# A two-layer block of attentions and experts, rebuilt: fp32 down products with tokens on the partitions, and selections grouped ahead of the distances

### What does this kernel compute?

```python
x = layernorm(x + L0_attn(x))      # gated linear attention, causal
x = layernorm(x + L0_ffn(x))       # 8 experts of 128x128, the best 2 weighed
x = layernorm(x + L1_attn(x))      # 16 heads of 8 lanes, weights by distance
x = layernorm(x + L1_ffn(x))       # 8 experts, 352 hidden lanes, the best 2 weighed

# L0_attn: k = elu(k * sigmoid(xn @ w_gate + b_gate)) + 1, q = elu(q) + 1
#   out = (causal(q k^T) v) / (sum_d q * cumsum(k) + 1e-6) @ w_proj + b_proj
# L1_attn
sq = q2 + k2^T - 2.0 * einsum('bhqd,bhkd->bhqk', Q, K)
W = (1e-4 + sqrt(maximum(sq, 0))) ** -2
W = W / (1e-4 + sum(W, -1))
O = G * (W @ V);  return X + O @ W_out^T + b_out
# L1_ffn
h = silu(einsum('td,ehd->teh', x, W1)) * einsum('td,ehd->teh', x, W3)
y = einsum('te,ted->td', cw, einsum('teh,edh->ted', h, W2))
```

### What was edited?

- Last stage: 22 units of 128 lanes (the last 96 lanes of three experts share a unit with a piece of the fourth). The down product is plain fp32 with h as the stationary side, so tokens lie on the partitions; a share is then a column for each partition, and VectorE does the weighing and the adding in one instruction for each expert and tile. The casts and remainders of h, the trip of the shares through DRAM and GpSimd's weighing are gone. Down products come 2 units behind instead of 4. The weights' rounding is cut in 11 pieces: 2 on ScalarE, 2 on VectorE, 7 on GpSimd, which makes all remainders.
- Second attention: all selection products are made at once, high parts first, the norms' last, and distances are made and clipped in pairs of heads over two banks; ScalarE clips the second pair and takes its root first.
- First attention: w_v and w_proj are multiplied first, so that the values need one product; biases come in as products with a row of ones; the deviations' inverses come from ScalarE's root and VectorE's reciprocal instead of GpSimd's power.
- Loads: the identity and the causal mask are made on the chip, several small loads are joined, and the order of the loads is another.

```diff
@@ second attention, TensorE
-            select(0)
-            select(1)
-            pe.wait_ge(s["x2"], 1)
-            distances(0)
-            select(2)
-            distances(1)
-            select(3)
-            distances(2)
-            distances(3)
+            for side in range(2):
+                pe.wait_ge(s["keys_high" if side else "lanes_high"], 1)
+                for g in range(GROUPS):
+                    group = slice(g * SLOT, (g + 1) * SLOT)
+                    mm(slots_of(g, side), sel_lanes[group, side, 0, :], lanes_high[group, side, :],
+                       start=g == 0 or side == 0, stop=False)
...
+            pe.wait_ge(s["norms"], 1)
+            for g in range(GROUPS):
+                for side in range(2):
+                    mm(slots_of(g, side), sel_norms[:, side * GROUPS + g, :], norms[:], start=False,
+                       stop=g == 0 or side == 1).then_inc(s["slots_p"], 1)
...
+            for pair in range(PAIRS):
...
+                distances(pair)
@@ second attention, ScalarE
-            place(0)
-            place(1)
-            for head in CLIP_ACT:
-                clip(head)
-            place(2)
-            roots(0)
-            place(3)
-            roots(1)
-            roots(2)
-            roots(3)
+            act.wait_ge(s["d_p"], 2)
+            nc.scalar.activation(w[:, 2:4, :], d_pairs[1], ACT.Relu, scale=-2.0).then_inc(s["u_act"], 1)
+            act.wait_ge(s["u_act"], 1)
+            for i in (1, 0, *range(2, PAIRS)):
+                root(i)
@@ second attention, VectorE
-                    nc.vector.tensor_scalar(w[:, head, :], d_banks[head % 4][:], -2.0, 0.0, ALU.mult, ALU.max
-                                            ).then_inc(s["u"], 1)
+                nc.vector.tensor_scalar(w[:, 2 * i:2 * i + 2, :], d_pairs[i % 4], -2.0, 0.0, ALU.mult, ALU.max
+                                        ).then_inc(s["u"], 1)
@@ ScalarE, between the last z and the second layernorm
-            round_weights(HIGHS_ACT[:1])
@@ last stage, TensorE
-                    if v < SPLIT:
-                        pe.wait_ge(s["h_low"], v + 1)
-                        start, stop = (ch == 0, ch == NCH - 1) if v < FIRST else (v == FIRST, v == SPLIT - 1)
-                        three(down_of(e), D, n, (moe_high[0:n, lanes], moe_low[0:n, lanes]),
-                              (h_high[v % RING], h_low[v % RING]), start, stop).then_inc(s["down_p"], 1)
-                        continue
...
+                    pe.wait_ge(s["h"], v + 1)
+                    for e, _, at, n in parts_of(v):
+                        if v == FIRST_OF[e] and e >= 4:
+                            pe.wait_ge(s["y"], TILES * (e - 3))
+                        for t in range(TILES):
+                            last = mm(y_of(e, t), h[v % RING][at:at + n, t * P:(t + 1) * P],
+                                      down_raw[at:at + n, v * D:(v + 1) * D], start=v == FIRST_OF[e] and t == 0,
+                                      stop=v == LAST_OF[e] and t == TILES - 1)
+                    last.then_inc(s["down_p"], 1)
@@ last stage, VectorE
+            def weigh(e):
+                dve.wait_ge(s["down_p"], LAST_OF[e] + 1)
+                for t in range(TILES):
+                    if e:
+                        dve.wait_ge(s["y"], TILES * (DONE.index(e) - 1) + t + 1)
+                    nc.vector.scalar_tensor_tensor(y[:, t, :], y_of(e, t), cw[:, t, e:e + 1], y[:, t, :] if e else x3[:, t, :],
+                                                   ALU.mult, ALU.add).then_inc(s["y"], 1)
...
-                    nc.vector.tensor_tensor(h_low[v % RING][0:n, :], h[v % RING][0:n, :], h_high[v % RING][0:n, :].bitcast(F32),
-                                            ALU.subtract).then_inc(s["h_low"], 1)
@@ last stage, SyncE
-            sp.wait_ge(s["cwT"], 1)
-            sp.dma_start(shares_dram.rearrange("e t p -> (e t) p"), cwT[:]).then_inc(s["shares"], 16)
-            sp.wait_ge(s["shares"], 16)
```

More of the change, by code:

```diff
@@ L29, with parts_of, gate_of, up_of @@
 GROUPS = HEADS // PER_GROUP
+PAIRS = HEADS // 2
 HID = 352
[L31 to L38, removed]
-REST = HID % P
[L40 to L59, removed]
+GATHER = 4
+UNITS = E * HID // P
+TURN = UNITS // 2
+REST = HID % P
+PART = P - REST
+PIECES = UNITS // 2
+def parts_of(u):
+    turn, j = divmod(u, TURN)
+    last = GATHER * turn + GATHER - 1
+    if j >= 3 * (GATHER - 1):
+        return [(last, (j - 3 * (GATHER - 1)) * P, 0, P)]
+    k, ch = divmod(j, 3)
+    if ch < 2:
+        return [(GATHER * turn + k, ch * P, 0, P)]
+    return [(GATHER * turn + k, 2 * P, 0, REST), (last, 2 * P + k * PART, REST, PART)]
+FIRST_OF, LAST_OF = ({e: f(u for u in range(UNITS) if any(p[0] == e for p in parts_of(u))) for e in range(E)}
+                     for f in (min, max))
+def gate_of(u):
+    return slice(2 * u * P, (2 * u + 1) * P)
+def up_of(u):
+    return slice((2 * u + 1) * P, (2 * u + 2) * P)
 def columns_of_piece(piece):
-    return slice(columns_of(piece * NCH)[0].start, columns_of(min(piece * NCH + NCH, UNITS) - 1)[2].stop)
+    return slice(piece * 4 * P, (piece + 1) * 4 * P)
 LN_EPS = 1e-5
@@ L89, in build @@
         sb = lambda name, shape, dt=F32: c.enter_context(nc.sbuf_tensor("sb_" + name, shape, dt))
[L90 to L100, removed]
@@ new lines, in build @@
+        psum = c.enter_context(nc.psum_tensor("bank", [P, 8, 512], F32))
+        bank = [psum[:, i, :] for i in range(8)]
+        names = """in_x in_gqk in_bgqk in_vp consts in_rows in_router in_exp0 in_front in_lanes in_norms
+            in_bqk in_gu0 in_gu1 in_gu2 in_gu3 in_down idle_high set stats0 std0 rstd0 xn
+            xnT_p xnT k_p gate_p q_p th kg kr q_exp qr k_exp feats ones w_vp_p w_vp b_v vp_p vp attn_p attn_dve attn_act
+            ctx_p den xb r1 stats1 std1 rstd1 x1 x1T_p x1T logits0_p logits0 y_p chain0 shifted0 exp0 picked0 coef0
+            z_dve z_one z_act r2_p r2 stats2 std2 std3 rstd2 rstd3 xc x2 x2T_p x2T q2_p k2_p selections squares lanes_high keys_high
+            lanes_low norms_p norms_high norms slots_p vg_p values gates slots_act slots_dve d_p u u_act dist logd
+            w product inverse halves w_pool w_dve avT_p avT av_p rden1 o0 o oT_p oT out_p xb0 xb1 stats4 std4 rstd4 x3
+            x3T_p x_high x_low x3T logits1_p logits1 chain1 shifted1 exp1 picked1 cw w_high_act w_high_dve w_high_pool w_low
+            gu_p silu h down_p y stats5 std5 rstd5 stored result""".split()
@@ L187, in build @@
         logits_bank, y_banks, r2_banks = bank[5], bank[1:5], bank[5:7]
[L188 to L193, removed]
+        qk_banks, norms_bank, vg_bank = bank[0:2], bank[2], bank[0]
+        d_pairs = [psum[:, i:i + 2, :] for i in (0, 4, 2, 6)]
+        first_slots, slot_banks = (bank[4], bank[5]), {1: bank[6], 2: bank[7], 3: bank[3]}
@@ L200, in build, with slots_of, y_of @@
         ORDER = (0, 1, 3, 2)
[L202 to L210, removed]
+        def slots_of(g, side):
+            return first_slots[side][:, 0:SEQ] if g == 0 else slot_banks[g][:, side * SEQ:(side + 1) * SEQ]
+        def y_of(e, t):
+            return down_banks[e % 4][:, t * D:(t + 1) * D]
@@ L300, in load @@
                 sp.dma_start(to, dram[name]).then_inc(s[sem], 16)
-            sp.dma_start(x[:], dram["x"].rearrange("(t p) d -> p t d", p=P)).then_inc(s["in_x"], 16)
-            load(consts[:], "consts", "in_consts")
-            load(w_proj[:], "w_proj", "in_proj")
+            load(first[:], "first", "in_x")
+            load(w_vp_raw[:], "w_vp", "in_vp")
+            load(rows[:], "rows", "in_rows")
             load(w_router[:], "w_router", "in_router")
+            load(w_exp0[:], "w_exp0", "in_exp0")
@@ L334, in _ @@
+            load(down_raw[:], "w_down", "in_down")
             for t in range(TILES):
@@ L340, in _ @@
         def _(pool):
-            pool.memset(minus_half[:], -0.5).then_inc(s["set"], 1)
+            pool.memset(ones_row[:], 1.0).then_inc(s["ones"], 1)
+            pool.memset(eps_row[:, 0:D], 0.0).then_inc(s["ones"], 1)
+            pool.memset(eps_row[:, D:D + 1], DEN_EPS).then_inc(s["ones"], 1)
+            pool.memset(unit[:], 1.0).then_inc(s["consts"], 1)
+            pool.wait_ge(s["consts"], 1)
+            pool.affine_select(ident, unit[:], pattern=[[1, P]], compare_op=ALU.is_equal, fill=0.0, base=0,
+                               channel_multiplier=-1).then_inc(s["consts"], 1)
+            pool.affine_select(causal, unit[:], pattern=[[1, P]], compare_op=ALU.is_ge, fill=0.0, base=0,
+                               channel_multiplier=-1).then_inc(s["consts"], 1)
             pool.memset(eps[:], SHEP_EPS).then_inc(s["set"], 1)
@@ L396, in _ @@
                                    ).then_inc(s["w_low"], 1)
-            for u in BY_POOL:
-                if u % NCH == 0:
-                    pool.wait_ge(s[f"share{u // NCH // 2}"], 16)
-                if u == FIRST + NCH - 1:
-                    pool.wait_ge(s["mixed"], 2 * 16)
```

(90 more changed lines are left out.)

519 lines of the change are left out of this document (186 added, 333 removed).

### What did one profiled run look like?

How to read it: one execution, slowest core, us unless ns; L and a number is a source line. 1 busy time by engine, 2 the same in 40 slices (tenths; PEclk the granted TensorE clock), 3 DMA queues, 4 the chain that set the end, 5 groups by cost and what they waited for, 6 DMA issues and landing times.

```text
span 113.1 us, 1727 instructions; the slowest of 8 cores (105.2 to 113.1 us)
## 1 busy us (share of the span) xinstructions
PE 95.4 (84%) x596; PEld 81.3 (72%) x596; DVE 76.5 (68%) x206; ACT 63.6 (56%) x110; POOL 44.4 (39%) x44
## 2 busy tenths in 40 slices
PE   4869969997799989999998189975999946998950
PEld 4759956695366667999744089964999946997950
DVE  3506465978614789999988863789955406689952
ACT  2217601699526999999999285372426513436510
POOL 2214020001999900589401970799000031845500
PEclk9999999999965555579999976998568885568888
DMA  1899999960000000000000000000000987000001
GB/s 48 160 285 263 390 323 315 349 245 3 0 0 0 0 0 9 0 0 0 0 0 0 0 6 0 0 0 0 0 9 0 70 202 234 7 0 0 0 6 46
DMA packets 3782, 8.40 MB, mean 74 GB/s; under 512 B 685, under 2 KB 2077, under 8 KB 3390
## 3 DMA queue, kind: packets, MB, share of 16 engines
q1 hardware_dynamic: 3342, 7.76, 23.7%
q10 hardware_dynamic: 432, 0.54, 2.4%
HBM read 8.15 MB, written 0.14 MB: 73 GB/s over the span
## 4 chain that ended last, share of the span: by engine, by line
PE 63%; DVE 14%; issue 7%; ACT 6%; DMA 5%; POOL 3%; DVEq 0%; SPq 0%; POOLq 0%
PE bank L890 15%; PE bank L1092 6%; PE bank L1094 5%; PE bank L1093 5%; DMA sb_consts<-consts 5%; PE bank L1002 4%; PE bank L1044 4%; DVE sb_h_low L858 3%; PE bank L991 3%; PE bank L947 3%; DVE sb_o L790 2%; PE bank L988 2%; POOL sb_silu L405 2%; PE bank L1136 2%; PE bank L893 2%
## 5 line engine op out<-in xcount | busy, mean ns | idle before, releaser
L890 PE MATMUL bank<-sb_idle_high 128*128 128x256 f32 x164 | 27.7, 329 | 1.5 <-DVE sb_idle_high L585 1.5
L890 PEld LDWEIGHTS bank<-sb_idle_high 128*128 128x128 f32 x164 | 25.3, 232 | 2.2 <-DVE sb_idle_high L585 1.5
L395 POOL TENSOR_TENSOR sb_moe_low<-sb_moe_raw,sb_moe_high 128x1088 fp32r<-128x1088 f32 (+2 forms) x8 | 19.7, 2483 | 6.8 <-ACT sb_moe_high L464 6.8
L563 ACT ACTIVATE sb_silu<-bank 128x256 f32<-128x256 f32 (+1 forms) x23 | 8.8, 383 | 14.2 <-PE bank L1094 12.9
L858 DVE TENSOR_TENSOR sb_h_low<-sb_h,sb_h_high 128x256 fp32r<-128x256 f32 (+1 forms) x19 | 13.2, 692 | 4.0 <-ACT sb_h_high L571 4.0
L1092 PE MATMUL bank<-sb_x_high,sb_moe_high 128*128 128x256 f32 (+1 forms) x44 | 14.4, 326 | 0.0
L1094 PE MATMUL bank<-sb_x_high,sb_moe_low 128*128 128x256 f32 (+1 forms) x44 | 14.2, 324 | 0.0
L1093 PE MATMUL bank<-sb_x_low,sb_moe_high 128*128 128x256 f32 (+1 forms) x44 | 14.2, 323 | 0.0
L850 DVE TENSOR_TENSOR sb_h<-bank,sb_silu 128x256 f32<-128x256 f32 (+1 forms) x23 | 9.5, 415 | 6.4 <-POOL sb_silu L405 3.8
L733 DVE TENSOR_SCALAR sb_w<-bank 128x512 f32<-128x512 f32 x14 | 8.6, 682 | 4.5 <-PE bank L1002 4.5
L1092 PE MATMUL bank<-sb_h_high,sb_moe_high 128*128 128x256 f32 (+1 forms) x19 | 7.3, 385 | 4.9 <-DVE sb_h_low L858 4.9
(11 more groups left out here) (210 smaller groups left out, 188.1 us busy)
## 6 DMA issues: line engine op xcount, KB each, us to landing
sb_moe_raw<-w_moe SPq DMA_DIRECT2D x2, 1088.0 KB, 11.7
sb_moe_raw<-w_moe SPq DMA_DIRECT2D x1, 1152.0 KB, 15.6
sb_share<-shares SPq DMA_DIRECT2D x4, 256.0 KB, 7.9
sb_moe_raw<-w_moe SPq DMA_DIRECT2D x1, 960.0 KB, 17.6
sb_w_exp<-w_exp SPq DMA_DIRECT2D x1, 512.0 KB, 8.7
sb_share_mixed<-shares SPq DMA_DIRECT2D x1, 288.0 KB, 8.0
sb_rows<-rows ACTq DMA_DIRECT2D x1, 264.0 KB, 6.3
sb_sel_norms_raw<-sel_norms SPq DMA_DIRECT2D x1, 260.0 KB
```

The lines of the kernel that those rows point to most:

```text
L395: pool.tensor_tensor(moe_low[:, lanes], moe_raw[:, lanes], moe_high[:, lanes].bitcast(F32), ALU.subtract).then_inc(s["w_low"], 1)
L563: nc.scalar.activation(silu[u % RING][0:n, :], gu_banks[u % 4][0:n, 0:SEQ], ACT.Silu).then_inc(s["silu"], 1)
L890: mm(bank[at][:, 0:SEQ], idle_high[:, 0:P], idle_high[:], start=True, stop=True)
```

### What were the times without the change?

| | |
|---|---|
| median of 3 runs | 113.66 us (112.87 to 115.01) |
| span of the profiled execution, slowest core (core 6) | 113.1 us; its cores took 105.2 to 113.1 us |
| busy in it | TensorE 95.4, weight loads 81.3, VectorE 76.5, ScalarE 63.6, GpSimd 44.4 us |
| mean granted TensorE clock | 0.819 on core 6, 0.919 on core 4 (105.2 us) |
| chain that ended last | TensorE 63%, VectorE 14%, issue 7%, ScalarE 6%, DMA 5%, GpSimd 3% |

### What was predicted before the run?

The prediction took the slowest core's expert stage, paced by TensorE and what feeds it, as the bound. From 113.7 us it took 3 us there and 4 us ahead of it: 106.7, say 107 us, range 102 to 112.5.

### Faster or slower?

Faster: a run takes 6.9% less time than it did.

The changed kernel takes 107.34 us (median of 6 runs, 105.91 to 108.85) against 114.25 us (6 runs, 112.87 to 115.01) for the kernel before on the same chips: ratio 0.931, 95% interval 0.923 to 0.939. It is faster by 6.9% (by the medians alone 6.0%).

A forecast was written before the change was run, and what follows sets the result against it.

The forecast's parts named there:

- the last stage has 26.5 us of TensorE's work at full clock: Expert stage: 126 rounded products, 56 fp32 down products and one fp32 unit take 35 us instead of 38, giving 3 us.
- what the change removes is waiting: Expert stage: removes the shares' DRAM trip (3.7 us at one place), casts and remainders of h, and weighing on GpSimd.
- 1.0 us from the rounding between ScalarE's last z and the table load: Ahead of the expert stage: weight rounding between ScalarE's last z and the table load goes, giving 1.0 us.
- 2 us from selections made while the norms are made: Between norms and first distances (30.63 to 33.88 us): selection products now mostly run while norms are made, giving 2 us.
- 1 us from the identity made on the chip, the folded value product and the earlier layernorm: Ahead of the expert stage: folded value product, identity made on the chip and earlier first layernorm together give 1 us.
- the tail loses nearly as much as it wins: Kernel's end: gains and losses nearly cancel, since the last expert is weighed behind the last product.
- The rival, TensorE held near 0.6 of full clock and 116 us: Expert stage: without gaps TensorE is held near 0.6 clock, 26.5 us become 44, kernel takes 116 us; slower 0.05.

### Why was the prediction right, and where its steps were wrong?

The forecast was 107 us, faster, in a range of 102 to 112.5; measured were 107.34 against 114.25. The sum was right and the direction too, but its terms were not: the stage won more than it was given, the first attention lost where it was to win, and that these made up for each other is luck.

**Main cause: h goes to TensorE as it is.** The down products in plain fp32 need neither the cast of h on ScalarE nor its remainder (h less its rounded part) on VectorE (0.41 and 0.69 us a unit, one behind the other, ahead of each of 19 down products). With that alone in the kernel before, features still on the partitions and the shares still spread through DRAM, it took 107.9 us against 114.8 (ratio 0.942, 0.935 to 0.949), and its last stage 29.3 us instead of 35.4, with 1.65 to 2.3 us of waits of TensorE in it, by core, instead of 4.5 to 6.9. With the three rounded products kept and only the work on h left out (on other data than the reference's), the stage took 30.4 us. The whole new last stage put into the kernel before gave 105.5 us against 114.8 (0.921). So this part explains all of the measured gain (0.931) and more; the regrouped attention alone gave 110.5 us (0.951), and the late start took about as much back on the slowest core.

**Step: the last stage has 26.5 us of TensorE's work at full clock, runs at a mean clock of 0.78 with 1 us of stalls, and takes 35 us.** Both halves were mis-sized. The work is more: 30.8 us, since rounded products follow each other at 0.117 us and not 0.107, and plain down products take 0.22 us in full units and 0.27 in split ones (with 0.31 for the product behind), not 0.215. And the clock loss was taken over from before, and did not come: the granted clock was 1.00 through the stage on all 8 cores, and TensorE waited for nothing, not even the forecast's 1 us. The stage won 4.7 us on the middle core, 7.7 against the slowest core of before, and not 3.

How much of that is clock can be read from before itself. Three of its cores kept 1.0 through the stage and took 34.9, 32.8 and 33.7 us; the five others, with stretches at 0.5 or 0.8125, took 34.9 to 38.5. Against the 29.3 us with plain products in place, 3.5 to 5.6 us are work and waits for h, and the clock comes on top with up to some 4 or 5 us, by core (an estimate from these figures).

**Step: what the change removes is waiting, first of all the trip of the shares through DRAM, with 3.7 us seen at one place.** The gaps were real, and GpSimd's weighing (it multiplies the shares into silu) stood behind the trip: TensorE waited 1.1 to 3.8 us, by core, between 20 and 25 us into the stage. But the trip was late because of the work on h. In the kernel before, the shares left for DRAM 11.8 to 12.4 us after the first gate product, and the write took 2.9 to 3.3 us. With plain down products and the trip left in, they left 9.9 us after it, the write took 1.3 to 1.4 us, and TensorE lost 0.4 and 0.6 us on two cores and nothing on six, although GpSimd still waited for the DMA on some. Why the write was quicker stays open: with the work on h left out and the rounded products kept, the shares left as early, the write took 2.6 to 3.5 us, and on five cores TensorE waited 0.5 to 2.6 us more. The forecast had a price for the trip alone, and named the work on h without one.

**Step: 1.0 us from the rounding between ScalarE's last z and the table load.** Nothing of it arrived. From the first router product to the first sum of squares it is 10.92 us before and 11.13 after (core 3). The table load did begin 1.0 us earlier, 5.3 us behind the router product instead of 6.3, but then ScalarE stood idle for 0.8 us until VectorE's statistics were there.

**Step: 2 us from selections made while the norms are made.** Right in mechanism: from the first sum of squares to the first distance it is 4.5 to 5.5 us before, by core, and 3.1 on five cores, 4.4 on three, after. It was too small as a sum for the attention, because the clipping in pairs and fewer copies on ScalarE let its roots come closer together. The chain of core 3 of the changed kernel:

```profile
31.44 0.52 PE bank L893 x2
...
31.98 0.38 ACT sb_slots L433
32.37 1.47 ACT sb_slots L436 x3
33.84 0.93 ACT sb_w L447
...
34.78 6.75 ACT sb_w L444 x7
```

ScalarE clips the second pair at 33.84 us (L447) and then roots without a gap (L444), ending its roots at 42.5 us where it ended them at 46.5 before. With the new second attention alone put into the kernel before, the weighing products came 4.1 us earlier.

**Step: 1 us from the identity made on the chip, the folded value product and the earlier layernorm.** It went the other way. The tokens' normalised form was ready at 4.9 to 5.6 us, but bias products of one row and idle products stood ahead of the transposes, which began at 7.6 to 9.6 us and not, as before, at 5.5 to 6.9. The first q with k product came up to 15.8 us instead of up to 13.4. With those products moved behind the transposes the changed kernel took 104.1 us.

**What was not foreseen at all:** 3.5 us between the attention's last weighing products and the first gate product, 10.1 us before and 6.6 after. A GpSimd remainder of 1152 columns (the low part of rounded weights) had held VectorE's last product for 2.2 to 2.4 us, where it takes 0.23. TensorE stood idle for it, on all 8 cores the granted clock then read 0.50 for 3.4 to 6.8 us, and the 16 idle products behind took 2.7 to 3.4 us by core instead of 1.9. Both are gone with the new last stage alone, where no remainder lies there.

**Step: the tail loses nearly as much as it wins.** That was judged rightly: from the last down product to the end it is 4.5 us before and 4.7 after. Of the 4.5 us, 0.44 are products that turn the sums back; they are counted in the 35.4 us of the stage, so the tail behind the stage is 4.0 us before and 4.7 after.

The rival, TensorE held near 0.6 of full clock and 116 us, did not come: the granted clock was 1.00 through the stage.

The sum on the middle core: the first gate product 6 us earlier and a stage of 4.7 us less make 10.7 us, of which the tail takes 0.7; the middle span fell from 110.7 to 100.2 us. On the slowest core of each profile it fell from 113.1 to 106.8 us only. That core is 2.5 us behind the middle before and 6.6 after: it starts 3.6 us late and loses 3 us more in the second attention.

### What carries over to other kernels?

At full clock, three rounded products are cheaper than one plain fp32 product on TensorE (0.35 against 0.43 us for 256 columns), but not when the parts have to be made on the way: count the cast and the remainder on the other engines before counting TensorE's time. Weights, whose parts can be made in idle time, are another case, as long as the remainders are short and lie where VectorE has nothing urgent (here one of 2.6 us held a product of 0.23 us for 2.4). And what stands in TensorE's queue ahead of the first real product is worth a look on every core, since the slowest one sets the time.

### What did the runs show of the hardware?

In the changed kernel the products of three cores take twice as long up to 11 to 14 us: the three bias products 2.92 against 1.56 us, six idle products 1.65 against 0.98, although the rows read a granted clock of 1.00 on late and early cores alike (the first line is core 3, an early one, the second core 2, a late one):

```profile
8.00:10.00 2.00, 2.00 (x15) 1.87 (x14) 0.29 (x1) 1.04 (x3) 0.70 (x1) 1.00 1.01 326
8.00:10.00 2.00, 2.00 (x9) 1.81 (x9) 0.00 (x0) 0.00 (x0) 0.64 (x1) 1.00 0.96 283
```

That 1.00 is no reading of the clock. The traces hold their first record of it at 11.1, 13.7 and 13.5 us on the three late cores and at 5.3 to 5.9 on the others, and on every core idle products follow each other at 0.21 us ahead of that record and at 0.12 behind it, as they do elsewhere at 0.50 and at 1.00. So the late cores stay at the half level (1.2 of 2.4 GHz) for longer, though TensorE was busy for 3.00 of 3.00 us on them from 6 to 9 us as from 9 to 12. Which cores are late changes between kernels with the same start: 0, 2 and 5 in the kernel before, 0 and 1 with the last stage alone changed, 5 and 7 with plain down products in place. What makes a core late stays open.

In the second attention the granted clock stands at 0.50 while TensorE is busy throughout, as in the kernel before on core 3:

```profile
33.00:39.00 6.00, 6.00 (x30) 4.10 (x29) 2.74 (x5) 3.99 (x9) 6.00 (x3) 0.50 0.00 0
```

It stays there for 13.7 or 17.1 us on all 8 cores; with the regrouped attention alone for 6.8 us on 7 of 8.

One plain fp32 product of 256 columns takes 0.43 us against 0.117 for a rounded one, 3.7 times. The Trainium skill, "FP8 and Floating Point Precision", section "TensorE Precision Notes", says that true fp32 takes four passes through the array; the trace agrees with 3.7.

What TensorE did before the clock fell in the last stage is the same each time. In all traces of this case it falls there 17 times from above to 0.50: on 5 cores of the kernel before (one of them twice), on 5 with the regrouped attention alone, and on 6 with the rounded products kept and the work on h left out. Each time TensorE had stood idle in one piece for 1.7 to 3.8 us, up to 2.6 us before the fall or around it. Where it had no wait of over 0.2 us in the stage (the changed kernel, the same with another start or with rounded down products, the last stage alone: 32 cores), the clock never fell, with plain down products and with rounded ones. So the kind of product alone does not decide it, and the clock that the stage won back goes with the waits that went. That a wait is enough is not shown: three cores of the kernel before had the same waits of 1.7 us and stayed at 1.00, and so did all 8 with plain down products in place, with one wait of 1.65 to 1.68 us. What decides between them stays open, and so does the level 0.8125, which only cores 6 and 7 of the kernel before show in these traces.
